# Finding each node's edge run from samples, counting relations from sorted lists, and spreading the edge preparation

**Profiler page.** How to read it: one execution, slowest core, us unless ns; L and a number is a source line. 1 busy time by engine, 2 the same in 40 slices (tenths; PEclk the granted TensorE clock), 3 DMA queues, 4 the chain that set the end, 5 groups by cost and what they waited for, 6 DMA issues and landing times.

```text
span 2350.9 us, 26012 instructions
## 1 busy us (share of the span) xinstructions
PE 2241.8 (95%) x10294; PEld 1826.0 (78%) x10294; DVE 1310.4 (56%) x1695; ACT 438.7 (19%) x623; POOL 710.6 (30%) x586
## 2 busy tenths in 40 slices
PE   5999997399999999999999999999999799999999
PEld 4877775288888888888888888899887687887787
DVE  6446549931666666666645556765782347424233
ACT  2111111011111111110121210122231213322121
POOL 3200030041555556644534334561111254000000
PEclk9999998699999999999999999999999999999999
DMA  6442230143778888875767768883016865213112
GB/s 213 176 118 76 71 102 30 57 116 118 257 246 291 287 318 287 294 271 173 278 224 236 257 222 287 280 301 135 27 46 237 327 235 179 69 57 107 49 37 74
DMA packets 186039, 420.98 MB, mean 179 GB/s; under 512 B 34309, under 2 KB 41078, under 8 KB 185916
## 3 DMA queue, kind: packets, MB, share of 16 engines
q1 hardware_dynamic: 122716, 233.42, 28.9%
q0 software_dynamic: 63200, 185.89, 23.7%
HBM read 356.62 MB, written 103.70 MB: 196 GB/s over the span
## 4 chain that ended last, share of the span: by engine, by line
PE 81%; DVE 7%; issue 5%; DMA 4%; POOL 2%; SPq 0%; ACT 0%; POOLq 0%; DVEq 0%; ACTq 0%
PE acc L926 72%; PE acc L921 5%; DVE top_codes L1225 1%; DMA th_d<-tu 1%; DVE rank L1215 1%; DVE held L1227 1%; PE misc L821 1%; PE tp L779 1%; POOL o L1731 1%; DVE Wlo L1080 1%; DVE above L1214 1%; POOL runs L1606 1%; DMA uio<-u_d 1%; PE misc L792 1%; DMA tx<-xn_d 0%
## 5 line engine op out<-in xcount | busy, mean ns | idle before, releaser
L926 PE MATMUL acc<-Whi,aThi 128*128 128x512 f32 (+1 forms) x2720 | 1088.0, 400 | 71.5 <-DVE Wlo L1080 34.5
L926 PE MATMUL acc<-Whi,aTlo 128*128 128x512 f32 (+1 forms) x2720 | 1076.1, 396 | 0.0
L926 PE MATMUL acc<-Wlo,aThi 128*128 128x512 f32 (+1 forms) x2720 | 1074.0, 395 | 0.0
L926 PEld LDWEIGHTS acc<-Whi,aThi 128*128 128x128 f32 (+1 forms) x2720 | 507.8, 187 | 197.6 <-DVE Wlo L1080 37.4
L1626 POOL DMA_INDIRECT ring<-y_d,edge x390 | 480.1, 1231 | 515.0 <-DVE U L1299 173.4
L926 PEld LDWEIGHTS acc<-Whi,aTlo 128*128 128x128 f32 (+1 forms) x2720 | 507.3, 187 | 128.0
L926 PEld LDWEIGHTS acc<-Wlo,aThi 128*128 128x128 f32 (+1 forms) x2720 | 508.9, 187 | 122.8 <-issue 0.2
L1080 DVE TENSOR_TENSOR Wlo<-Wraw,Whi 128x1024 fp32r<-128x1024 f32 x149 | 186.4, 1253 | 266.4 <-ACT Whi L936 265.7
L961 ACT COPY res<-acc 128x512 f32<-128x512 f32 (+1 forms) x180 | 105.6, 587 | 931.4 <-PE acc L926 788.9
L1299 DVE SCALAR_TENSOR_TENSOR U<-ring,edge,U 128x1024 f32<-128x1024 f32 x180 | 230.3, 1279 | 33.1 <-DMA ring<-y_d,edge 32.8
L1299 DVE SCALAR_TENSOR_TENSOR odd<-ring,edge,odd 128x1024 f32<-128x1024 f32 x170 | 217.7, 1281 | 47.7 <-DMA ring<-y_d,edge 46.9
(11 more groups left out here) (182 smaller groups left out, 1272.8 us busy)
## 6 DMA issues: line engine op xcount, KB each, us to landing
y_d<-res SPq DMA_DIRECT2D x144, 256.0 KB
Wraw<-in_L_gnn_weight SPq DMA_DIRECT2D x61, 512.0 KB, 4.8
Wraw<-in_L_gnn_w_gate SPq DMA_DIRECT2D x16, 512.0 KB, 6.4
ring<-y_d,edge POOLq DMA_INDIRECT x390, 6.5
xr<-in_x SPq DMA_DIRECT2D x9, 512.0 KB, 3.8
xn_d<-xnb SPq DMA_DIRECT2D x9, 512.0 KB, 3.0
xs_d<-xr SPq DMA_DIRECT2D x9, 512.0 KB, 3.8
ur_d<-res SPq DMA_DIRECT2D x18, 256.0 KB
```

Source lines behind the costliest of these rows:

```text
L926: mm = nc.tensor.matmul(to, a[:, k, rows(i)], b[:, s % 2, k, :], start=start, stop=stop)
```

**Timings so far.**

- time, median of 3 runs: 2356.18 us (2354.4 to 2358.92)
- the profiled execution: 2352.61 us, span 2350.9 us
- TensorE busy: 2241.8 us, 95% of the span
- VectorE, GpSimd, ScalarE busy: 56%, 30%, 19%
- chain of work that ended last: PE 81%, DVE 7%, issue 5%, DMA 4%, POOL 2%

**Reference program.**

```python
xn = _layernorm(x, axis=-1)
out = xn @ root + bias
for r in range(8):
    mask = (edge_type == r)
    sums = segment_sum(xn[src] * mask[:, None], dst, num_segments=n)
    cnt = segment_sum(mask, dst, num_segments=n)
    out = out + (sums / maximum(cnt, 1)[:, None]) @ weight[r]
```

**Change tried.** A node's run is found by comparing node x 10000 with every 64th code (625 samples, now with the target in the code) and counting those below. The counts by relation are summed from the sorted lists. The one-hot matmuls are left out; they stay in a path that is taken only for inputs that the fast path can't hold. The preparation is spread over units 21 to 80: sorted lists over units 41 to 70, ranks over units 43 to 72 (two of three units each), tables at units 58, 59, 73 and 74. The checks of the edges' order move from the start of VectorE's program to unit 17, and GpSimd makes the codes without waiting for VectorE. Cut to its core:

```diff
-            def count_step(n):
-
-                pe.wait_ge(cnt_oh, 2 * (n + 1))
-                for j in range(CB):
-                    mm = nc.tensor.matmul(misc[:, 0:B], oh_node[0:EP, n % 2, j, :], oh_bucket[0:EP, n % 2, j, :],
-                                          start=(n == 0 and j == 0), stop=(n == COUNTS - 1 and j == CB - 1))
-                mm.then_inc(cnt_mm, 1)
-
...
+            def load_samples():
+                sp.wait_ge(codes_st, 48)
+                for i in range(2):
+                    sp.wait_ge(xn_st[i], 16 * (T // 2))
+                    sp.wait_ge(xs_st[i], 16 * (T // 2))
+                sp.dma_start(sample_row[:, :], sample_d.rearrange("(o n) -> o n", o=1).to_broadcast([128, SAMPLES])
+                             ).then_inc(samples_in, 16)
...
-                    if q == 43:
+                    if q == 21:
+                        load_samples()
+                    if q == 41:
                         store_keys()
-                    if q == 47:
+                    if q == 42:
                         load_keys()
-                    if q == 63:
+                    if q == 61:
                         load_edges(0)
-                    if q == 69:
+                    if q == 76:
                         load_edges(1)
...
+            def count_below(t):
+
+                if t == 0:
+                    dve.wait_ge(samples_in, 16)
+                    dve.wait_ge(const, 4)
+                chain(nc.vector.tensor_scalar(below[:, :], sample_row[:, :], node_code[:, t:t + 1], None, ALU.is_lt))
+                chain(nc.vector.tensor_reduce(below_n[:, t:t + 1], below[:, :], AX.X, ALU.add))
+
+            def run_places():
+
+                chain(nc.vector.tensor_scalar(most[:, :], below_n[:, :], 1.0, 1.0, ALU.max, ALU.subtract))
+                nc.vector.tensor_copy(run_row[:, 0, :], most[:, :]).then_inc(run_made, 1)
+                nc.vector.tensor_copy(run_row[:, 1, :], below_n[:, :]).then_inc(run_made, 1)
+                dve.wait_ge(run_made, 2)
+                chain(nc.vector.tensor_scalar(run_row[:, 1, :], most[:, :], 1.0, None, ALU.add))
+                dve.sem_inc(run_made, 1)
+
...
+            def run_codes():
+
+                dve.wait_ge(runs_in, 16 * 2 * T)
+                chain(nc.vector.tensor_tensor(runs[:, :, :], runs[:, :, :], across(node_code[:, :]), ALU.subtract))
+
+            def run_half(h):
+
+                lowest, beyond = float(h * HALF_R * N), float((h + 1) * HALF_R * N)
+                chain(nc.vector.tensor_scalar(within[:, h, :, :], runs[:, :, :], lowest, None, ALU.is_ge))
+                chain(nc.vector.scalar_tensor_tensor(within[:, h, :, :], runs[:, :, :], beyond, within[:, h, :, :],
+                                                     ALU.is_lt, ALU.mult))
+                step.inc(nc.vector.tensor_reduce(bad[:, 1 + h:2 + h], within[:, h, :, 2 * RUN - 1], AX.X, ALU.max))
+                chain(nc.vector.tensor_reduce(cnt[:, h, :], within[:, h, :, :], AX.X, ALU.add))
+
+            def run_keys():
+
+                chain(nc.vector.tensor_scalar(key[:, :, :], cnt[:, :, :], 2048.0, None, ALU.mult))
                 nc.vector.tensor_tensor(key[:, :, :], key[:, :, :],
                                         turned_key[:, :].unsqueeze(1).to_broadcast([128, 2, T]), ALU.add
                                         ).then_inc(key_made, 1)
-                dve.wait_ge(inv_done, 1)
...
+            def hold_half(h):
+
+                chain(nc.vector.tensor_tensor(held[:, h, :, :], within[:, h, :, :], runs[:, :, :], ALU.mult))
+                chain(nc.vector.tensor_tensor(held[:, h, :, :], held[:, h, :, :], everywhere(next_places[:, :]),
+                                              ALU.subtract))
...
+            def tables_weights(h):
+
+                top = top_codes[:, h, :, :]
+                rows_of = table[:, h, :, 0:2 * WIDE].rearrange("p t (c e) -> p t c e", e=2)
                 for r in range(HALF_R):
-                    to = part_w if r else weigh
-                    n = (h * HALF_R + r) * T
-                    chain(nc.vector.scalar_tensor_tensor(
-                        to[:, :, :], relation[:, :, :], float(r),
-                        inv[:, n:n + T].unsqueeze(2).to_broadcast([128, T, WIDE]), ALU.is_equal, ALU.mult))
-                    if r:
-                        chain(nc.vector.tensor_tensor(weigh[:, :, :], weigh[:, :, :], part_w[:, :, :], ALU.add))
-                step.inc(nc.vector.scalar_tensor_tensor(rows_of[:, :, :, 1].bitcast(F32), top, 0.0, weigh[:, :, :],
-                                                        ALU.is_ge, ALU.mult))
+                    step.inc(nc.vector.scalar_tensor_tensor(of_r[:, r, :, :], relation[:, :, :], float(r),
+                                                            weigh[:, :, :], ALU.is_equal, ALU.mult))
+                step.wait(dve)
+                for r in range(HALF_R):
+                    step.inc(nc.vector.tensor_reduce(inv[:, r, :], of_r[:, r, :, :], AX.X, ALU.add))
+                step.wait(dve)
+                chain(nc.vector.tensor_scalar(inv[:, :, :], inv[:, :, :], 1.0, None, ALU.max))
+                chain(nc.vector.reciprocal(inv[:, :, :], inv[:, :, :]))
+                for r in range(HALF_R):
+                    step.inc(nc.vector.tensor_tensor(of_r[:, r, :, :], of_r[:, r, :, :],
+                                                     inv[:, r, :].unsqueeze(2).to_broadcast([128, T, WIDE]), ALU.mult))
...
-                    if k in (1, 5) and 0 <= 2 * q + k // 5 - 40 < COUNTS:
-                        count_step(2 * q + k // 5 - 40)
-                    if q == 41 and k == 3:
-                        in_degrees()
-                    if q == 42 and k == 5:
+                    if q == 17 and k == 6:
+                        edge_order()
+                    if 23 <= q < 28 and k in (2, 6):
+                        count_below(2 * (q - 23) + k // 6)
+                    if q == 28 and k == 2:
                         run_places()
-                    if q == 43 and k == 2:
-                        run_inside()
-                    if q == 45 and k == 2:
+                    if q == 36 and k == 2:
+                        run_codes()
+                    if q in (36, 37) and k == 6:
+                        run_half(q - 36)
+                    if q == 38 and k == 2:
                         run_keys()
-                    if q in (45, 46) and k == 6:
-                        run_half(q - 45)
-                    if 48 <= q < 48 + T and k in (1, 5):
-                        rank_tile((q - 48) // 5, 2 * ((q - 48) % 5) + k // 5)
-                    if q in (53, 58) and k == 0:
-                        ranks_whole((q - 53) // 5)
-                    if 48 <= q < 48 + T and k in (2, 6):
-                        top_of((q - 48) // 5, 2 * ((q - 48) % 5) + k // 5)
-                    if q in (59, 61) and k == 2:
-                        tables((q - 59) // 2)
-                    if q == 75 and k == 5:
+                    if q in (38, 39) and k == 6:
+                        hold_half(q - 38)
+                    if k == 1 and 41 <= q < 71 and (q - 41) % 3 < 2:
+                        top_of((q - 41) // 15, 2 * ((q - 41) % 15 // 3) + (q - 41) % 3)
+                    if k == 5 and 43 <= q < 73 and (q - 43) % 3 < 2:
+                        rank_tile((q - 43) // 15, 2 * ((q - 43) % 15 // 3) + (q - 43) % 3)
+                    if q in (58, 73) and k == 1:
+                        ranks_whole((q - 58) // 15)
+                    if q in (58, 73) and k == 2:
+                        tables((q - 58) // 15)
+                    if q in (59, 74) and k == 1:
+                        tables_weights((q - 59) // 15)
+                    if q == 78 and k == 5:
                         columns_over()
-                    if q == 77 and k == 2:
+                    if q == 80 and k == 2:
                         which_path()
                     for j in STEP_AT.get(K * q + k, ()):
```

More of the change, by code:

```diff
@@ L28 @@
 EP, EC = 125, 320
-CB = 8
-COUNTS = EC // CB
 B = R * T
+CODES = R * N
 NOBODY = 1 << 20
 RUN = 64
-RUN_ROWS = E // RUN + 2
+RUN_ROWS = E // RUN + 1
+SAMPLES = E // RUN
 COLS_OF = [40, 23, 21, 19, 18, 17, 16, 15, 14, 12]
@@ L196, in build @@
         code_d = dram("code_d", [RUN_ROWS, RUN])
+        sample_d = dram("sample_d", [SAMPLES])
         key_d = dram("key_d", [2, T * 128])
@@ L220, in build @@
         iota = put("iota", [128, 128])
-        inv = put("inv", [128, B])
         stats = put("stats", [128, 16])
@@ L249, in build @@
         raw_edges = at(e_at, "raw_edges", [128, 4, EC], I32)
[L250 to L262, removed]
+        code = at(e_at + 5120, "code", [128, EC])
+        tmp = at(e_at + 6400, "tmp", [128, EC])
+        falls = at(e_at + 7680, "falls", [128, EC])
+        tail = at(e_at + 8960, "tail", [128, 1])
+        samples = at(e_at + 8992, "samples", [128, EC // RUN])
+        assert e_at + 9024 <= end
```

(149 more changed lines are left out.)

65 lines of the change are left out of this document (15 added, 50 removed).

**Outcome.** New time over old: 0.9634, so faster.

The changed kernel takes 2269.94 us (median of 4 runs, 2268.45 to 2271.66), the kernel before 2355.78 us in the same comparison: ratio 0.9634, 95% interval 0.9617 to 0.9651, or 85.8 us less. The profiled execution has a span of 2266.6 us instead of 2350.9 us, and TensorE is busy 98% of it.

The account below looks back on a forecast made before the run. TensorE was taken to bound the kernel nearly everywhere, outside two stretches of the first half. Sorting 63, counting 16, first one-hot wait 3 and start 2, less 6 of new waits, save 78 us: 2278 us, range 2265 to 2296 us.

Parts of the forecast that it names:

- the term for new waits: Around units 75 to 79, TensorE's check may wait for the second tables' stores and loads while SyncE stands still: 6 us charged.
- The main cause: From 380 to 480 us TensorE makes 159 matmuls worth 37 us, waiting behind VectorE's sorting; 63 us lost, lowered clock included.
- How the late splits reach TensorE: From 380 to 480 us, TensorE waits for low weights that stand behind the sorting in VectorE's order; part of the 63 us.
- VectorE keeps up when the sort is spread: Two ranks and lists per three units, with low weights, make 12.2 of 16.6 us; about 10 us behind at unit 58, covered.
- Counting: From 180 to 300 us, 51 ns a counting matmul, about 16 us for all 320, plus some 3 us awaiting the first one-hot.
- The start: At the kernel's start, a gain of perhaps 2 us.
- The chain itself: Second tables end near unit 75; their 10 scattered stores and 11 loads need about 22 us before the check at unit 79.
- The way to a slower end: Late tables hold SyncE, stalling TensorE at both tables and delaying gathering: 84 us returned and 15 more, 2371 us; slower 0.02.

**Why the prediction was right.**

The prediction was 2278 us, in a range of 2265 to 2296 us; the kernel takes 2269.94 us, 85.8 us less than before where 78 were forecast. The cause was the one it named; two of its steps were told too simply, and the term for new waits was mis-sized. What it stood on, point by point:

- **The main cause: the edge preparation no longer stands packed in VectorE's order.** The prediction gave 63 us for it, from the 159 matmuls in 100 us. Shown: with all of the old order put back into the changed kernel (late run preparation, ranks and lists in ten units, both tables behind them) it took 2332.9 us, 63.0 us more; the 21.1 us that then remain to the kernel before (2353.98 us beside that run) equal what the changed kernel had gained by the end of unit 47, 21.1 us, mostly from counting. VectorE's work is the same in either order: the two steps of a rank take 1487 and 893 ns, 1486 and 885 ns before. What differs is how long its splits, which make the low parts of the weights, wait behind that work: they came 23.8 us apart in the kernel before. By the Trainium skill ("TensorE: Matmul & The Clock Gate", section "Architectural detail: the array is 16× 32×32, not 1× 128×128") VectorE's queue is a strict first-in, first-out one; the trace agrees, in that four ranks and four lists, with one cast of 0.17 us, fill the 22.6 us between those two splits.
- **How the late splits reach TensorE was told too simply.** The prediction had it wait for low weights alone. Of TensorE's waits from 340 to 500 us before, 28.8 us were for low weights and 27.3 us for copies that ScalarE couldn't make, because stores stood behind a weight load on SyncE that itself waited for a split. The size is not touched by this, as both waits end with the same splits; which of the two would bind alone was not tried. The waits alone do not make the 63 us: in the kernel before, from 380 to 480 us, TensorE was idle for 55.6 us and busy for 44.38 us, where its 159 matmuls at 0.230 us are worth 36.6 us. Most of the 7.8 us between is the lowered clock: the granted clock was 0.73 in the mean there, against 1.00 after, and behind TensorE's four long waits 33 matmuls start mostly 0.43 us apart instead of 0.23 us, which makes 7.0 us.
- **Part of the loss was not the packed sort but its late start.** The prediction put all 63 us down to ranks, lists and splits. With ranks, lists and tables packed but the runs fetched early the kernel took 2310.4 us, 40.5 us over the changed one; fetching the runs late as well, at unit 42 instead of 28, added the other 22.5 us. In both of these runs TensorE waited 34.0 us for low weights; its wait for ScalarE's copies grew from 10.4 to 29.6 us. The two are no fixed shares: with the sort alone spread in the kernel before, whose runs are fetched late, 63.7 us were gained between units 47 and 61 and 10 us given back by unit 82. The sum was right because it was read from the whole stretch.
- **VectorE keeps up when the sort is spread.** The prediction had 12.2 us of work in 16.6 us, 73%; in the changed kernel VectorE was busy 64.81 of the 100 us from 380 to 480 us, and TensorE made 433 matmuls there instead of 159, without a wait for low weights. The forecast's 5.3 us for a rank and a list takes in a third instruction of a list, MATCH_VALUE_LOAD (80 of them, 7.4 us), which is not among the rows it names; those alone make 4.95 us. In the trace before, pairs started 5.64 us apart.
- **Counting: 16 us and 3 us of a first wait.** TensorE was busy 120.00 of 120 us in that stretch, so that this gain came from fewer matmuls and not from idle time. 320 added matmuls of that shape made the changed kernel 14.3 us longer, 15.2 us between units 20 and 40 of its trace, 45 to 48 ns each; the kernels before and after differ there by 15.3 us, and at unit 20 by another 4.2 us, 3.3 of them the wait for the first one-hot. By the Trainium skill ("TensorE: Matmul & The Clock Gate", section "Back-to-back issue gap") an isolated matmul of 80 columns at the full clock would be an estimated 36 ns, 11.5 us for 320; the measured 45 to 48 ns decide.
- **The start: 2 us forecast, 1.2 us at unit 19.** The edge checks that left VectorE's start took 2.3 us, and TensorE's first units end 0.9 to 1.4 us earlier.
- **New waits: 6 us forecast, 0.8 us measured.** This is the mis-sized term, and the larger part of the 8 us by which the forecast was too careful. The chain itself was sized well: the second tables were done at 458.9 us and the last load landed at 481.75 us, 22.9 us later where 22 were forecast. But VectorE, which waits there for nothing but ScalarE's halves of the weights, was done with the tables as unit 74 ended (copied out at 458.6 us), so that the chain had the four units, about 22 us, up to the check at unit 79, and TensorE waited only 0.6 us for it. SyncE did stand still, 33.6 us in all, and ScalarE waited 21.8 us for stores, without any wait of TensorE's for either.

The last point in the rows of the changed kernel. VectorE's timeline: the second tables' last piece, the wait for the loaded tables, the check's two last steps:

```profile
458.72 0.17 DVE L1238 COPY table<-cnt 128x10 f32<-128x10 f32 x1
...
481.75 0.17 DVE L1246 TENSOR_TENSOR most<-whose,caps 128x10 f32<-128x10 f32 x1 [8.98 <-DMA whose<-slot_d]
...
482.35 0.15 DVE L1249 TENSOR_SCALAR bad<-bad 128x1 f32<-128x1 f32 x1
483.04 0.16 DVE L1254 TENSOR_SCALAR meta<-misc 128x1 int32<-128x1 f32 x1 [0.54 <-PE misc L808]
```

SyncE's waits, 280 to 500 us:

```profile
SPq L582 <- DMA slot_d<-table,slot: 33.6, 2, 20.7
SPq L496 <- DVE Wlo L1080: 29.4, 13, 3.6
```

ScalarE's, 340 to 500 us, and all of TensorE's from 160 to 600 us:

```profile
ACT res L961 <- DMA y_d<-res: 21.8, 3, 11.1
```

```profile
PE misc L808 <- DVE bad L1249: 0.6, 1, 0.6
```

The way to a slower end that the prediction named, SyncE held by late tables until TensorE starves, is real but needs lateness. In the run with ranks and lists alone packed, whose first edge load stood at unit 61, SyncE waited 31.5 us at once, and 12 us were lost there. In the changed kernel it waited 20.7 us and 12.9 us, and TensorE lost nothing by it: its accumulators and the three result buffers covered both stops.

**What to carry to other kernels.**

Read a stretch's loss from the matmuls that it should hold, and then look for everything that the slow engine does in order, not only for the row that waits: here the weights' splits, the loads that they free and the stores behind these loads all hung on one sort. Work of which only the end matters is best spread so thin that it leaves idle time in every unit, and long chains ahead of it (here 20 fetches one by one, for which VectorE waited 23.2 us in the kernel before) are best started many units early. In an in-order queue that also carries stores, a load placed ahead of its data's time costs as much as the data is late, less what the buffers cover.

**What the runs showed of the hardware.**

- Fetches by indices on GpSimd go out one behind another: 20 of them, 128 rows each, took 1.00 us of GpSimd and 0.30 us to the next for most, a mean of 1.36 us apart in the kernel before (the first at 299.55, the last at 325.45 us) and 1.34 us in the changed one (197.81 to 223.26 us).
- Small bf16 matmuls (125x128 by 125x80) among long f32 ones cost 45 to 48 ns each of TensorE's time, by 320 added ones, where their own rows say 204 ns.
- VectorE's busy share does not tell whether TensorE starves behind it: with the sort alone spread in the kernel before, VectorE was busy 93.76 of 100 us and TensorE 96.62, with splits at 376.0, 388.5 and 397.7 us; in the kernel before VectorE was busy 93.56 us and TensorE 44.38, with splits 23.8 us apart.
